# Two-layer transformer block: clearing in six portions, two sums on GpSimd, one normalisation moved

**Profiler page.** The page is one execution under the profiler, slowest core; times in us unless marked ns, Lnnn a source line. Parts: engine busy times, 40 slices in busy tenths (PEclk is TensorE's granted clock), DMA queues, the critical chain, the costliest instruction groups (busy, mean ns, idle before and its releaser), DMA issues. The chain is left out here.

```text
span 1859.4 us, 41181 instructions
## 1 busy us (share of the span) xinstructions
PE 1671.3 (90%) x15334; PEld 730.1 (39%) x15334; DVE 1480.3 (80%) x2251; ACT 1388.0 (75%) x2699; POOL 677.9 (36%) x1059
## 2 busy tenths in 40 slices
PE   4799979999999999899586899999999999998994
PEld 2222212222222224899564222232222222238894
DVE  4899878999999992544576999999999999925544
ACT  4499868999999988444344699999998999984441
POOL 3700013243334314476435600133433243243762
PEclk9899989999999999999798999999999999999997
DMA  3344441011112103477303211111110121024775
GB/s 117 113 149 145 151 143 49 25 50 38 27 41 55 33 8 111 151 242 242 128 1 102 88 26 26 32 50 25 50 38 25 36 60 34 8 84 158 235 238 204
DMA packets 102072, 164.47 MB, mean 88 GB/s; under 512 B 38080, under 2 KB 61120, under 8 KB 101872
## 3 DMA queue, kind: packets, MB, share of 16 engines
q1 hardware_dynamic: 92784, 143.07, 25.1%
q0 software_dynamic: 9088, 18.76, 2.8%
HBM read 98.29 MB, written 57.42 MB: 84 GB/s over the span
## 5 line engine op out<-in xcount | busy, mean ns | idle before, releaser
L1186 DVE TENSOR_REDUCE nmax<-ps 128x2 f32<-128x1024 f32 x1024 | 1177.8, 1219 | 87.8 <-PE ps L1798 86.7
L964 ACT ACTIVATE pbuf<-ps 128x512 f32<-128x512 f32 x2048 | 1107.0, 597 | 105.5 <-PE ps L1784 84.8
L1813 PE MATMUL ps<-pbuf,vst 128*32 128x256 f32 x8192 | 658.8, 394 | 25.1 <-ACT ct L941 25.1
L1784 PE MATMUL ps<-qs,ks 51*128 51x512 bf16 x2048 | 411.5, 390 | 16.2 <-DMA qs<-nm_scratch 14.2
L1798 PE MATMUL ps<-ks,qs 48*128 48x512 bf16 x2048 | 398.9, 386 | 30.0 <-DVE nmax L1186 25.0
L1813 PEld LDWEIGHTS ps<-pbuf,vst 128*32 128x32 f32 x8192 | 164.6, 108 | 393.0 <-issue 220.3
L1784 PEld LDWEIGHTS ps<-qs,ks 51*128 51x128 bf16 x2048 | 103.7, 93 | 443.8 <-ACT pbuf L964 380.3
L1013 ACT ACTIVATE mh<-ps,wt 128x256 f32<-128x256 f32 x312 | 126.1, 470 | 145.9 <-PE ps L1921 145.9
L618 POOL CAST nm<-negm 128x16 bf16<-128x16 f32 x64 | 13.0, 203 | 511.3 <-DVE negm L1194 511.1
L761 POOL DMA_INDIRECT y_scratch<-ysb,goes x156 | 151.1, 969 | 84.5 <-DVE ysb L1541 49.3
L1921 PE MATMUL ps<-mx,wt 128*128 128x256 f32 x624 | 151.7, 387 | 3.1 <-DVE mx L1523 3.1
(11 more groups left out here) (256 smaller groups left out, 1127.5 us busy)
## 6 DMA issues: line engine op xcount, KB each, us to landing
wt<-in_w SPq DMA_DIRECT2D x78, 578.0 KB
rows_scratch<-wt SPq DMA_DIRECT2D x52, 417.5 KB, 5.0
part_scratch<-qkv SPq DMA_DIRECT2D x32, 384.0 KB, 2.6
ks<-part_scratch SPq DMA_DIRECT2D x384, 32.0 KB
qs<-part_scratch SPq DMA_DIRECT2D x384, 32.0 KB
xt<-rows_scratch SPq DMA_DIRECT2D x78, 130.0 KB
qkv<-y_scratch SPq DMA_DIRECT2D x16, 512.0 KB, 7.2
qkv<-ct SPq DMA_DIRECT2D x240, 16.0 KB
```

What stands on the lines that cost most here:

```text
L964: act.activation(pbuf[:, step % 3, u, :], ps[:, s_bank(i), :], ACT.Exp, scale=SCALE).then_inc(s_taken, 1)
L1186: dve.tensor_reduce(nmax[:, half, kh, 4 * j + 2 * u:4 * j + 2 * u + 2], ps[:, bank:bank + 2, :], AX.X, ALU.max, negate=True).then_inc(max_ ...
L1784: mm(ps[:, bank, :], ks[G % 3][rows, u // 2, s % 8 * P:(s % 8 + 1) * P], qs[G % 3][rows, u // 2, s // 8 * 512:s // 8 * 512 + 512], start=True,
L1813: last = mm(ps[32 * u:32 * u + 32, PV_BANK, cut], vst[G % 2][:, s % 8, u, :], pbuf[:, (G * 16 + s) % 3, u, cut], start=(s % 8 == 0 and par ...
```

**Old kernel.**

| what | value |
|---|---|
| time, median of 3 (lowest, highest) | 1864.12 us (1863.53, 1865.08) |
| profiled execution: its time / its span | 1861.23 us / 1859.4 us |
| PE busy | 1671.3 us (90%) |
| DVE busy | 1480.3 us (80%) |
| ACT busy | 1388.0 us (75%) |
| POOL busy | 677.9 us (36%) |
| clearing stores, DMA rows_scratch<-wt | 52 x 417.5 KB, 5.0 us to landing |
| PE's waits for qs<-nm_scratch (the maxima), 180 to 300 us | 14.2 us in 3 waits, the longest 8.2 us |
| between the layers, one addition of 128x1024 on VectorE (L1559, L1560) | 1.22 us |
| PE idle before L1969 at 949.55 us, ended by VectorE's copy rzt (L1589) | 3.47 us |
| mean granted TensorE clock | 0.962 of full |

**Reference program.**

```python
# x: (4, 1024, 128) float32; 16 heads of 8; 8 experts of width 512, top 2 of them
x = x + 0.5 * ffn(layernorm(x))          # first layer
x = x + retention(layernorm(x))          # the part between the layers
x = x + 0.5 * ffn(layernorm(x))          # second layer

def ffn(x, ...):
    h = layernorm(x, g1, b1)
    q, k, v = h @ Wq, h @ Wk, h @ Wv
    x = x + softmax(q k^T / sqrt(8)) v @ Wo      # full attention, 1024 x 1024 per batch and head
    m = layernorm(x, g2, b2)
    wts, idx = top_k(softmax(m @ Wg), 2)         # each token goes to two experts
    y = gelu(m @ W1[e] + b1[e]) @ W2[e] + b2[e]
    return x + sum of wts * y over the two experts

def retention(x, ...):
    D[i, j] = 0.96875 ** (i - j) for i >= j, else 0
    return (x @ Wq) (x @ Wk)^T * D  @  (x @ Wv)
```

**Change tried.** Three edits. The 52 clearing stores are issued in six portions (8, 9, 9, 8, 9, 9) by groups 0 to 5, where before four portions of 13 were issued by groups 0 to 3. In `retain`, the sums for batches 2 and 3, two additions of 128x1024 each, are done by GpSimd after its work of steps 0 and 1; before, VectorE did them in steps 0 and 2. And ScalarE normalises chunks 2 and 3 for the next layer before it takes the last two square roots; before, it did so after them. The additions for batches 0 and 1 stay on VectorE.

```diff
@@ SyncE, attend
-                    if layer == 0 and 0 <= g < 4:
-                        clear_rows(range(CLEARS * g // 4, CLEARS * (g + 1) // 4))
+                    if layer == 0 and 0 <= g < 6:
+                        clear_rows(range(CLEARS * g // 6, CLEARS * (g + 1) // 6))
@@ GpSimd, retain
+                def add_batch(b):
+
+                    pool.wait_ge(x_halved, CHUNKS)
+                    pool.wait_ge(y_loaded[b], 32)
+                    pool.wait_ge(x_summed, b)
+                    xs = x[:, b * KT * D:(b + 1) * KT * D]
+                    chain.link(pool.tensor_tensor(xs, xs, y_sb[:, b, 0, :], ALU.add))
+                    pool.tensor_tensor(xs, xs, y_sb[:, b, 1, :], ALU.add).then_inc(x_summed, 1)
...
                 for n in range(STEPS):
                     decayed_z(n)
                     decayed_u(n)
+                    if n < 2:
+                        add_batch(n + 2)
                     if n in (5, 6):
                         split_q(n - 5)
@@ ScalarE, retain
+                for c in (2, 3):
+                    normed(1, c)
                 std(11, batch(2, 2))
                 std(12, batch(2, 2))
-                for c in (2, 3):
-                    normed(1, c)
@@ VectorE, retain
-                    if n == 0:
-                        add_batch(0, 2)
-                    elif n == 1:
+                    if n == 1:
                         batch_stats(2)
                         scales(2, 5)
                     elif n == 2:
                         twice_normed(slice(0, KT), 6, next_scaled)
-                        add_batch(0, 3)
```

**Forecast.** The first attention was taken as paced by VectorE's maxima until SyncE's queue, holding clearing stores, falls behind. Gains of 16 us there and 6 us between the layers sum to 22: 1864 - 22 = 1842 us, between 1834 and 1853.

**After the run.** Run time went down by 1.1%.

| what | before | after |
|---|---|---|
| time, median of 4 | 1863.82 us (1857.73 to 1865.08) | 1842.03 us (1838.89 to 1843.59) |
| ratio, 95% interval | | 0.9886 (0.9864 to 0.9908) |
| profiled execution, span | 1859.4 us | 1837.1 us |
| PE busy | 1671.3 us | 1657.7 us |
| DVE busy | 1480.3 us | 1477.4 us |

A forecast was written before the change was run, and what follows sets the result against it.

The forecast's parts named there:

- The clearing costs 27.3 us, and six portions give back 16: First layer's attention: clearing costs 27.3 us over nine half groups against the second layer; shorter portions gain 16 us.
- forecast to start 7 us sooner: Group 4's transpose, 19.8 us behind its cast: about 7 us sooner, 4.2 from its own portion, the rest earlier backlog.
- 10 to 12 were expected: First layer: groups 4 and 5 now clear too, a half group of 5 stalls 3 to 5 us; 10 to 12 us remain.
- The rival: Clearing in groups 4 and 5 meets share traffic: 24 us lost, slow sums 5 more, 1871 us; chance of slower 0.02.
- 8.4 us a portion: SyncE's queue: 8 or 9 stores hold it 8.4 us, scaled from 12.57 us for 13, so 4.2 us less.
- Two sums moved to GpSimd give 3.4 us: Between the layers: VectorE loses two additions ahead of the turned copy TensorE awaits; 2.4 us there, 1 us for matmuls.
- 1 us for a better clock: Between the layers: 1 us gained by matmuls that no longer follow a long gap.
- just fits: Between the layers: GpSimd must do its first sum in about 5 us before scaling the next chunk, which just fits.
- The normalisation ahead of the square roots gives 3 us: Between the layers: the second batch's normalisation, 3.17 us, leaves the way to the projections for idle ScalarE time; 3 us gained.
- the 6 us from between the layers: 2.4 us of additions, 1 us for matmuls, 3 us of normalisation; Pool's later work and stack loads may keep 1 us.

**Why the prediction came out, and where it was wrong.**

**The main cause.** The kernel is 1.1% faster (1863.8 to 1842.0 us) because the clearing of DRAM rows in the first layer, which goes through the same SyncE queue as the maxima of the attention, is spread over six portions of 8 or 9 stores in place of four of 13. With this edit alone the kernel took 1842.07 us against 1860.41 us, 18.3 us less; all three edits together took 1842.03 us. A half group is the stretch from one cast of the negated maxima to the next. In the traces the twelve half groups that hold the clearing went from 254.3 to 237.7 us; the same twelve in the second layer, which clears nothing, take 228.6 us. Four half groups that took 20.7 to 22.6 us take 18.2 to 18.6 us now, and the one behind them, whose maxima waited longest for the queue, went from 31.1 to 22.1 us.

**The clearing costs 27.3 us, and six portions give back 16: right.** The price came from comparing the two layers of one trace: nine half groups took 194.5 us with clearing and 167.3 us without. With half of the bytes written at the very start and 13 half-sized stores in each of four portions, the same nine took 169.0 us. The gain over twelve half groups was 16.5 us by the trace. The transpose of the maxima in group 4, forecast to start 7 us sooner behind its cast, started 9.0 us sooner (19.8 to 10.8 us), as the portion ahead of it took 6.83 us and not 8.4. All clearing together now leaves 9.2 us of stalls where 10 to 12 were expected. The rival, that two more half groups stall as the worst one did and 24 us are lost, did not come: in groups 4 and 5 no half group is now more than 3.5 us longer than its like in the second layer.

**Why shorter portions are shorter holds: only half said.** The prediction scaled 12.57 us by the number of stores, to 8.4 us a portion; the portions took 6.8 us for 8 stores and 7.9 to 8.0 us for 9. What counts is the bytes. A store issues in 0.43 us while the DMA engines have room and in 1.03 us once they are wholly busy at about 400 GB/s; 13 stores of half the size held the queue for 6.4 us. Queue and traffic are thus two sides of one thing: with the clearing issued by GpSimd, in the same portions of 13 and with SyncE's queue free of it, the kernel took 1852.4 us, only 0.5% less than before, and the maxima then waited up to 6.5 us for their own small transfer to land (these bursts also began 1 us behind a cast, right ahead of that transfer, where SyncE's began 10 to 19 us behind it, so that the run doesn't part the issuer from the moment). What helps is a smaller burst, out of the way before the next small transfer on which the softmax hangs. The second portion is now issued to its end by the time of the next cast; the transpose starts 1.1 us behind that cast and takes 1.14 us, where it started 9.7 us behind it and took 2.22 us, and the half group that begins with this cast takes 18.2 us where it took 21.6 us.

**Two sums moved to GpSimd give 3.4 us: wrong.** The step that failed is the sum of 2.4 us of additions and 1 us for a better clock. (The retention between the layers runs in eight steps, 0 to 7; a step is counted from its products with the turned copy to the next.) TensorE's wait before the products of step 4 did shrink by 2.4 us, from 3.47 to 1.07 us, but the time came back in two places.

First, step 2 to step 3 took 9.1 us in place of 7.8. Each of GpSimd's additions of 128x1024 took 2.36 us (VectorE's took 1.23 us, one of them 2.17 us beside other work of GpSimd), and the second still ran when VectorE came to its chain of small operations, which ends in the copy that TensorE waits for. A 128x8 addition that takes 0.17 us alone took 1.33 us and ended 0.02 us behind GpSimd's sum, and the last operation of 128x8 took 0.72 us for 0.17, ending 0.02 us behind GpSimd's next operation. From that addition to the products it took 5.36 us, before 3.85 us. TensorE also waited 0.95 us for the chunk that GpSimd scaled late, but inside that time.

Second, step 3 to step 4 became only 0.98 us shorter (9.93 to 8.95 us). Behind the two waits the two products took 2.08 us in place of 1.13 us; the granted clock was 0.83 of full from there to step 4, where it was 0.93 before (full is 2.4 GHz, the lower level 1.2 GHz), and ScalarE's next chunk, which follows its copies of TensorE's results, started 3.98 us behind them in place of 2.55 us. The 1 us for a better clock thus had the wrong sign in this stretch.

From step 2 to step 4 it took 18.0 us in the two kernels with the sums on GpSimd and 17.7 to 17.8 us in the four others whose marks are given; from the first addition to the products of step 4 it took 39.6 and 39.8 us, and 39.6 to 40.4 us in the others. The prediction had noted that GpSimd's first sum "just fits"; what did not fit was the second, and what VectorE loses beside it had been given no price. The whole change without this edit took 1839.6 us, no slower than with it.

The Trainium skill says in "GPSIMD Engine Reference", section "Key points", that GpSimd shares its SBUF interfaces with VectorE and that VectorE is about twice as fast for elementwise work. The trace agrees on both: 2.36 against 1.23 us, and the small addition that took 1.33 us in place of 0.17.

**The normalisation ahead of the square roots gives 3 us: right where it stands, not shown in the time.** From the last result addition to the first cast of the second layer's maxima it took 40.0 us in all three kernels with the edit and 43.1 us in all without. The two half groups behind it took 0.9 to 5.1 us more than in the kernel before (the granted clock over them was 0.78 where they took the 5.1), but 1.1 and 1.3 us more also in two kernels without the edit, so it isn't settled how much is kept.

**The total, 1842 us, was met more exactly than its terms.** Of the 22 us, 16 were the clearing as forecast; the 6 us from between the layers can't be found in the time, so that the sum came out at 1842 partly by luck. In the two traces compared, single stretches with the same code part by up to 3.7 us. Clearing alone gained 18.3 us by its runs, and the kernel before ran at a median of 1863.8 us in one set and 1860.4 us in another. With an interval of 4 us to either side, a net effect of the other two edits of 2 or 3 us can't be excluded.

**What to carry to other kernels.**

Where one layer does something extra and its twin doesn't, subtract their periods: it gives the price of the extra work without a model. A bulk transfer that shares DMA engines with small transfers on the critical path should be cut into bursts that drain before the next small one, and counted in bytes, since the issuing queue slows to the traffic's pace; moving it to another issuer gave back only 7.2 of 25.7 us here, with the bursts at other moments too. Before work is moved to an idle engine, ask when that engine's next result is due and what its neighbour runs beside it, not only how long it idles.

**What the runs showed of the hardware.**

The clearing from GpSimd issued 13 stores in 6.92 us where SyncE needed up to 12.57 us for the same bytes, but its stores took a median of 7.3 us to land in place of 5.0 us: a burst that was issued faster landed more slowly.

Small VectorE operations beside GpSimd's work ended when GpSimd's operation ended, within 0.03 us: the 128x8 additions of 1.33 us and 1.06 us beside sums of 128x1024 in two runs. They took 0.17 us alone.

Single executions of the same code part by a few us where TensorE's clock comes back sooner or later. These are the stretches from 92 to 110 us, ahead of any clearing, of the kernel before and of the kernel after (columns as above):

```profile
92.00:110.00 18.00, 18.00 (x164) 4.07 (x167) 16.28 (x15) 14.99 (x29) 0.93 (x4) 0.83 0.24 71
```

```profile
92.00:110.00 18.00, 18.00 (x193) 5.51 (x192) 18.00 (x18) 17.25 (x33) 1.63 (x8) 1.00 0.25 71
```

TensorE is busy throughout in both, with a granted clock of 0.83 in one and 1.00 in the other, and 164 and 193 matmuls done. The first shown cast comes 2.5 us later with the lower one. Between the layers kernels whose code doesn't differ up to there took 81.4 to 85.2 us up to the last result addition. Effects of 3 us were therefore judged here by single marks and not by the time.
